# A bias add moved from GpSimd to VectorE, and a rounding pass shared out anew between VectorE and ScalarE

### Which function is being tuned?

```python
for Wa, ba in ((W_att0, b_att0), (W_att1, b_att1)):
    kv = bitnet_linear(image_embeds, Wa, ba)
    k = jnp.concatenate([kv, kv], axis=-1)
    scores = jnp.einsum('bse,bpe->bsp', fused, k) * inv_sqrt_e
    attn = jax.nn.softmax(scores, axis=-1)
    fused = fused + 0.1 * jnp.einsum('bsp,bpe->bse', attn, k)
...
h = jax.nn.relu(bitnet_linear(concatenated, W_f1, b_f1))
return bitnet_linear(h, W_f2, b_f2)
```

### What was edited?

The residual's bias is added by VectorE in four pieces of 128 x 512, one behind each of the units 3 to 6 of `bit_attention`; GpSimd has no work in that stage. In `bit_feed_forward` the rounded hidden layer `hq` has a buffer for each of the four batches instead of two. ScalarE does the first step of batches 1, 2 and 3 and the second step of batch 3; VectorE does both steps of batch 0 and the second of batches 1 and 2.

```diff
     with nc.Block() as block:
-        @block.gpsimd
-        def _(pool):
-            nc.gpsimd.tensor_tensor(x_res[:], x_res[:], b_f2[:].unsqueeze(1).broadcast_to([P, TILES, D]), ALU.add).then_inc(x_ready, 1)
-            pool.wait_ge(x_ready, 1)
-
...
                 weigh(u)
                 if u:
                     add(u - 1)
+                if RAISED_AT <= u < RAISED_AT + B:
+                    xb = x_res[:, (u - RAISED_AT) * NT:(u - RAISED_AT + 1) * NT, :]
+                    step(nc.vector.tensor_tensor(xb, xb, b_f2[:].unsqueeze(1).broadcast_to([P, NT, D]), ALU.add))
...
             for b in range(B):
-                pe.wait_ge(hq_ready, b + 1)
+                if b < B - 1:
+                    pe.wait_ge(hq_ready, b + 1)
+                else:
+                    pe.wait_ge(hq_last, 1)
...
             act.wait_ge(inv_ready, 1)
-            for b in range(B):
+            for b in range(1, B):
                 nc.scalar.activation(hT[:, b], hT[:, b], ACT.Identity, bias=magic[:], scale=inv[:]).then_inc(h_moved, 1)
+            act.wait_ge(h_moved, B - 1)
+            nc.scalar.activation(hq[:, B - 1], hT[:, B - 1], ACT.Identity, bias=minus_magic[:]).then_inc(hq_last, 1)
...
             nc.vector.reciprocal(inv[:], gm.one[:]).then_inc(inv_ready, 1)
+            v.wait_ge(inv_ready, 1)
+            step(nc.vector.tensor_scalar(hT[:, 0], hT[:, 0], inv[:], MAGIC, ALU.mult, ALU.add))
             step(nc.vector.tensor_tensor(sc[:], ws[:, 6:7], gm.one[:], ALU.mult))
             settle()
...
-            for b in range(B):
-                v.wait_ge(h_moved, b + 1)
-                if b >= 2:
-
-                    v.wait_ge(y_psum, b - 1)
-                nc.vector.tensor_scalar(hq[:, b % 2], hT[:, b], -MAGIC, None, ALU.add).then_inc(hq_ready, 1)
+            for b in range(B - 1):
+                if b:
+                    v.wait_ge(h_moved, b)
+                nc.vector.tensor_scalar(hq[:, b], hT[:, b], -MAGIC, None, ALU.add).then_inc(hq_ready, 1)
                 if b:
                     add(b - 1)
-
                     v.wait_ge(x_ready, b)
                     statistics_next(v, ch, x_res, b - 1)
+            add(B - 2)
+            v.wait_ge(x_ready, B - 1)
+            statistics_next(v, ch, x_res, B - 2)
             add(B - 1)
             v.wait_ge(x_ready, B)
```

More of the change, by code:

```diff
@@ L1577, in scores_of @@
         return ps_s[:, u % R, t // 2, (t % 2) * KV:(t % 2 + 1) * KV]
-    x_ready = sem("x_ready")
+    RAISED_AT = 3
     with nc.Block() as block:
-        @block.gpsimd
-        def _(pool):
-            nc.gpsimd.tensor_tensor(x_res[:], x_res[:], b_f2[:].unsqueeze(1).broadcast_to([P, TILES, D]), ALU.add).then_inc(x_ready, 1)
-            pool.wait_ge(x_ready, 1)
         @block.tensor
@@ L1696, in bit_feed_forward @@
     fq = sb("fq", [P, B, S], BF16)
-    hT, hq = sb("hT", [P, B, FT, S]), sb("hq", [P, 2, FT, S], BF16)
-    hmax, magic = sb("hmax", [P, B * FT]), sb("magic", [P, 1])
+    hT, hq = sb("hT", [P, B, FT, S]), sb("hq", [P, B, FT, S], BF16)
+    hmax, magic, minus_magic = sb("hmax", [P, B * FT]), sb("magic", [P, 1]), sb("minus_magic", [P, 1])
     ps_h, ps_y, ps_m = psum("ps_h", [P, FT, S]), psum("ps_y", [P, 2, S]), psum("ps_m", [P, 512])
@@ L1701, in bit_feed_forward @@
     dve = sem("dve_b")
-    bias_ready, inv_ready, hmax_ready, h_moved = (sem(n) for n in ("bias_ready", "inv_ready", "hmax_ready", "h_moved"))
+    bias_ready, inv_ready, hmax_ready, h_moved, hq_last = (sem(n) for n in ("bias_ready", "inv_ready", "hmax_ready", "h_moved", "hq_last"))
     aq_ready, avg_psum, fq_ready, h_psum, h_ready, hq_ready, y_psum, x_ready = (
@@ L1731, in _ @@
                     for c in range(FT):
-                        last = nc.tensor.matmul(ps_y[:, b % 2, t * D:(t + 1) * D], hq[:, b % 2, c, t * P:(t + 1) * P], wT[:, I_F2 + c, :], start=(c == 0), stop=(c == FT - 1))
+                        last = nc.tensor.matmul(ps_y[:, b % 2, t * D:(t + 1) * D], hq[:, b, c, t * P:(t + 1) * P], wT[:, I_F2 + c, :], start=(c == 0), stop=(c == FT - 1))
                 last.then_inc(y_psum, 1)
@@ L1751, in _ @@
             step(nc.vector.memset(magic[:], MAGIC))
+            step(nc.vector.memset(minus_magic[:], -MAGIC))
             step(nc.vector.tensor_reduce(col[:, 0:1], fmax[:], AX.X, ALU.max))
```

### Where does the old version spend its time?

How to read it: one execution, slowest core, us unless ns; L and a number is a source line. 1 busy time by engine, 2 the same in 40 slices (tenths; PEclk the granted TensorE clock), 3 DMA queues, 4 the chain that set the end, 5 groups by cost and what they waited for, 6 DMA issues and landing times. The chain is left out here.

```text
span 607.9 us, 9115 instructions
## 1 busy us (share of the span) xinstructions
PE 447.6 (74%) x2555; PEld 298.8 (49%) x2568; DVE 408.3 (67%) x981; ACT 250.0 (41%) x562; POOL 179.7 (30%) x216
## 2 busy tenths in 40 slices
PE   3348777878888656796734598546997999999991
PEld 1125322333324234564523455124565899999961
DVE  5777587695877758789967466778684454554535
ACT  1134265656655231332253364470311545545420
POOL 4353562002023411112310200004005676675320
PEclk9986689999999957868756899656999999999996
DMA  7576800000000000000000000003941111111034
GB/s 205 92 131 128 119 1 2 3 1 3 0 8 7 2 1 0 1 1 0 1 0 0 1 1 1 0 0 98 352 105 32 43 47 46 44 43 34 20 86 126
DMA packets 34744, 27.10 MB, mean 45 GB/s; under 512 B 11213, under 2 KB 30232, under 8 KB 34710
## 3 DMA queue, kind: packets, MB, share of 16 engines
q1 hardware_dynamic: 31957, 21.98, 15.6%
q0 software_dynamic: 2752, 4.73, 2.8%
HBM read 20.25 MB, written 6.70 MB: 44 GB/s over the span
## 5 line engine op out<-in xcount | busy, mean ns | idle before, releaser
L2260 DVE TENSOR_TENSOR experts_hT<-experts_sg,experts_ps_u 128x512 f32<-128x512 f32 x39 | 26.8, 688 | 56.3 <-ACT experts_sg L2092 56.3
L2021 PE MATMUL experts_ps_g<-experts_xT,experts_c 128*128 128x128 f32 x312 | 60.5, 276 | 2.9 <-DVE experts_c L2253 1.6
L2022 PE MATMUL experts_ps_u<-experts_xT,experts_c 128*128 128x128 f32 x312 | 60.3, 275 | 0.0
L1917 POOL DMA_INDIRECT experts_x_in<-normal_tokens,experts_x_at x39 | 38.1, 976 | 50.8 <-DVE experts_x_at L2247 39.2
L950 ACT ACTIVATE attend_probs<-attend_ps_s 128x512 f32<-128x512 f32 x80 | 46.1, 595 | 13.5 <-PE attend_ps_s L776 8.7
L1922 POOL DMA_INDIRECT outputs_by_rank<-experts_y_sb,experts_y_at x39 | 39.2, 1006 | 36.1 <-ACT experts_y_sb L2097 21.3
L2021 PEld LDWEIGHTS experts_ps_g<-experts_xT,experts_c 128*128 128x128 f32 x312 | 47.3, 192 | 3.4 <-issue 1.8
L2022 PEld LDWEIGHTS experts_ps_u<-experts_xT,experts_c 128*128 128x128 f32 x312 | 47.4, 192 | 0.0
L927 ACT ACTIVATE attend_moved<-attend_ps_p 128x308 bf16<-128x308 f32 x71 | 29.5, 428 | 37.9 <-PE attend_ps_p L755 37.1
L2032 PE MATMUL experts_ps_y<-experts_c,experts_hT 128*128 128x128 f32 x312 | 43.2, 281 | 0.0
L755 PE MATMUL attend_ps_p<-att_ks,att_qs 96*128 (+1 forms) x112 | 34.2, 322 | 9.8 <-DVE attend_top L1003 6.4
(11 more groups left out here) (404 smaller groups left out, 1074.4 us busy)
## 6 DMA issues: line engine op xcount, KB each, us to landing
experts_w<-in_L_ffn_w_e SPq DMA_DIRECT2D x2, 2048.0 KB, 12.3
att_qs<-q_pieces SPq DMA_DIRECT2D x24, 128.0 KB, 6.8
experts_w<-in_L_ffn_w_e SPq DMA_DIRECT2D x8, 256.0 KB, 5.9
experts_back<-outputs_by_rank SPq DMA_DIRECT2D x8, 256.0 KB, 4.7
q_pieces<-project_qp SPq DMA_DIRECT2D x4, 384.0 KB, 6.1
all_x_res<-in_x SPq DMA_DIRECT2D x4, 256.0 KB, 3.7
normal_tokens<-experts_xn SPq DMA_DIRECT2D x4, 256.0 KB, 3.9
out<-all_x_res SPq DMA_DIRECT2D x4, 256.0 KB, 2.2
```

The lines of the kernel that those rows point to most:

```text
L1917: nc.gpsimd.indirect_dma_start(x_in[:, r, :], None, x_d, bass.IndirectOffsetOnAxis(ap=x_at[:, s:s + 1], axis=0)).then_inc(tile_in[r], 16)
L2021: nc.tensor.matmul(ps_g[:, r % 2, c * P:(c + 1) * P], c1[:, k, c * P:(c + 1) * P], xT[:, k, :], start=True, stop=True)
L2022: last = nc.tensor.matmul(ps_u[:, r % 2, c * P:(c + 1) * P], c3[:, k, c * P:(c + 1) * P], xT[:, k, :], start=True, stop=True)
L2260: nc.vector.tensor_tensor(hT[:, r % R, :], sg[:, r % R, :], ps_u[:, r % 2, :], ALU.mult).then_inc(h_ready, 1)
```

### How fast was the old version?

| | |
|---|---|
| median of 3 runs | 610.24 us (609.24 to 610.96) |
| the profiled execution, its time | 609.72 us |
| its span in the profile | 607.9 us |
| mean granted TensorE clock, of full | 0.867 |
| busy: TensorE, VectorE, ScalarE, GpSimd | 74%, 67%, 41%, 30% |
| `bit_attention`, first score to last add | 336.19 to 382.85 us |
| `bit_feed_forward`, rounding of the hidden layer to the last add | 401.90 to 416.89 us |

### What happened to the run time?

Change in run time: -1.1%.

| | before | changed |
|---|---|---|
| median | 610.49 us (4 runs, 609.24 to 610.96) | 603.94 us (4 runs, 600.86 to 606.36) |
| the profiled execution, its time | 609.72 us | 604.26 us |
| its span | 607.9 us | 602.4 us |
| mean granted clock, of full | 0.867 | 0.868 |

The ratio is 0.9893, with a 95% interval of 0.9845 to 0.9941. In a later session the same changed kernel took 603.20 us (7 runs) beside 610.12 us, a ratio of 0.9904 (0.9871 to 0.9937).

The account below looks back on a forecast made before the run. Attention and feed-forward's end were taken as chains over several engines with a barrier at the end, so shorter links shorten the kernel: 3.66 + 0.9 + 2.1, about 6.7 us off 610.24, gives 603.6 us, range 601.0 to 605.9.

Parts of the forecast that it names:

- Without the GpSimd add 3.66 us go from the head of the attention: Head of the attention: VectorE's first 128x4 scaling takes 0.17 us instead of 3.83 without the GpSimd add, saving 3.66 us.
- Four VectorE adds of about 0.7 us fit into its waits and cost nothing: Attention: four 128x512 VectorE adds, about 0.7 us each, fit into waits of 1.63 or 0.91 us for the scores.
- The clock behind the shorter stall may give up to 1.9 us, counted as 0.9: Attention's first unit, 6.26 us against 4.36 steady: TensorE's clock may hold, worth up to 1.9 us, counted as 0.9.
- The feed-forward's end loses 0.9 us at its head and 1.25 on VectorE's chain, 2.1 together: Feed-forward's end: first product starts 0.9 us earlier, batch 3's second step of 1.25 us leaves VectorE's chain; together 2.1 us.
- Nothing later depends on an absolute time, so the gain reaches the end: Stages after the feed-forward: none depends on an absolute time, so the whole gain, about 6.7 us, reaches the kernel's end.
- A slower kernel if the expert stage, about 184 us long, loses four points of clock: Expert stage: shifted idle times cost four points of granted clock, some 7.5 us, ending near 611.1 us; chance of slower 0.02.
- 4.6 were counted: Attention's two terms of the forecast: 3.66 us from the head of the stage and 0.9 us from the clock.

### Why was the prediction right in its sum and wrong in one step?

The prediction was 603.6 us (601.0 to 605.9); the medians were 603.94 and 603.20. The main cause of the gain is a stall that is gone from the attention. GpSimd's one add of 128x2048 took 4.50 us at the head of the stage, and VectorE's 128x4 scaling, which the first exponentials wait for, was held until it ended: 3.83 us, and 0.17 without it. With only the bias add moved to VectorE the kernel took 604.29 us beside 610.32. With a GpSimd add of the same size put back into the changed kernel, into a buffer that nothing reads, the scaling took 3.98 us, the attention 47.33 us against 42.98, and the kernel 609.19 us. The rounding shared out anew ends the feed-forward 2.31 us sooner in the profile, of which less reaches the end.

- *Without the GpSimd add 3.66 us go from the head of the attention.* Right: the first exponentials started 6.02 us behind the first score before, and 2.36 behind it in the changed kernel.
- *Four VectorE adds of about 0.7 us fit into its waits and cost nothing.* Right: 0.68 us each, and 0.31 us of waiting was left in the tightest unit. VectorE was not the point, though: with GpSimd adding the bias in four pieces of 1.27 us in the same waits the stage took 42.14 us and the kernel 605.15.
- *The clock behind the shorter stall may give up to 1.9 us, counted as 0.9.* In the changed kernel the attention lost 4.25 us in all, so 0.6 beside the stall: TensorE still fell to half clock, for some 3 us against 7. With the four GpSimd pieces the half clock ended within about a microsecond of the stage's start, and the stage lost 5.1 us, 1.4 beside the stall. With the bias add alone moved to VectorE it lasted 10 us, and the stage took 45.55 us, 1.7 less than before and so less than the stall. There the clock took 2.0 us back, outside the range of 0 to 1.9, in a kernel whose first units do the same work.
- *The feed-forward's end loses 0.9 us at its head and 1.25 on VectorE's chain, 2.1 together.* Right in the stage: VectorE's first add came 0.82 us sooner after the start of rounding (4.60 us against 5.42), the last add 1.97 us sooner, and the next stage, the expert stage, opened 2.31 us sooner, as before TensorE's spare products at half clock had run past VectorE's last add.
- *Nothing later depends on an absolute time, so the gain reaches the end.* This step failed. What it left out is the clock that TensorE has in the first 10 us of the expert stage, which depends on what went before. With the rounding shared out anew and the bias add left as before, the kernel took 609.76 us beside 610.32, 0.6 us less and not 2.1. TensorE no longer waits for VectorE's rounding of batch 3, ends sooner, and sat idle for 2.91 us; the next stage then ran its first 10 us at a granted clock of 0.50, that is 1.2 GHz, and took 191.34 us against 189.93. With eight more spare products behind the last real one the idle time was 1.19 us, the clock stayed at full, the stage took 188.78 us and the kernel 607.10.
- In the other direction, with only the bias add moved, the expert stage ran at full clock and took 188.66 us, 1.27 less than before. In the changed kernel, with both parts, the clock was full at first, fell to half 4.3 us into the stage for some 3 us, and the stage took 190.03 and 190.17 us. The kernel before shows nearly that (0.85, 0.72, 0.78 in the first three windows, against 1.00, 0.71 and 0.79) and 189.93 us. So in these profiles one part alone costs 1.41 us in the expert stage and the other alone saves 1.27, and with both it is 0.1 us longer than before; nothing in the prediction foresaw that, and that the stage's gains reach the end of the changed kernel is luck. That the idle time of 1.44 us made the changed kernel's clock fall is not shown, as the kernel before has 0.30 us and the same fall.
- *A slower kernel if the expert stage, about 184 us long, loses four points of clock.* This did not come: from its tenth microsecond the stage ran at full clock in all eight profiles, and the mean over the kernel was 0.867 before and 0.868 changed. By the marks used here the stage is 189.93 us long.

By the medians the bias add alone gives 6.0 us where 4.6 were counted, and the rounding alone 0.6 where 2.1 were. The interval of the first is 3.2 to 9.3 us and includes the 4.6; that of the second ends at 2.1. Only the second miss is therefore at the edge of what these runs can tell.

What the Trainium skill says bears on the stall: "SBUF — State Buffer", section "Who interferes with whom", has GpSimd and VectorE share one pair of SBUF ports, which a `tensor_scalar` from SBUF to SBUF may take whole, and "Whoever issues first gets the shared pair for the whole instruction; the other fully blocks". The traces agree: the scaling, which started 0.69 us behind the GpSimd add, ended with it (0.03 us behind it with the add put back), and in the changed kernel a power on GpSimd that started 0.25 us behind a 1.22 us TENSOR_SCALAR took 1.84 us where it takes 1.01 alone. The section also has an instruction with one SBUF input outside those modes run free, and the reciprocal inside a GpSimd piece kept its 0.17 us.

What stays open is what sets the clock at the start of the expert stage. It was full in both profiles with the faster attention and the rounding of before, and 0.85, 0.72 and 0.78 in the kernel before, though TensorE was idle for 0.30 us at the boundary in all three. And the size of the rounding's share, 0.6 us alone and 0.4 to 1.1 on top of the moved bias add (603.94 and 603.20 against 604.29), is smaller than what the medians resolve. The changed kernel with eight more spare products was not run.

### What carries over to other kernels?

A tiny VectorE instruction that takes as long as what is left of a GpSimd one may be held by it (here 3.83 us instead of 0.17): look in the timeline for such twins. Before moving GpSimd's work to another engine, try it where VectorE waits for another engine, in pieces no longer than that wait. An engine that ends its stage sooner is not yet a gain: where TensorE then sits idle at the barrier, read the granted clock of the next stage's first microseconds, and try a few spare products up to the barrier. And check a sum stage by stage: here 1.4 us more and 1.3 less in a stage that the change did not touch cancelled in the total.

### What was not expected of the hardware?

The expert stage, 190 us long and at full clock from its tenth microsecond until TensorE's work runs out, differed by up to 3.3 us between profiles (188.31 to 191.57), and the levels in its first 10 us were the same in every pair of kernels that had the same two parts: 191.34 and 191.57 us behind an attention with the stall and the new rounding, 188.66 and 188.31 behind an attention without it and the old rounding, 190.03 and 190.17 with both new. Nearly all of the difference is there after 12 us: one VectorE instruction that waits for the products of the experts' gate starts 9.76 to 12.41 us into the stage. The half clock inside the attention lasted from about 1 to 10 us over kernels whose first units do the same work.
